# Running a ternary feed-forward inside a state-space scan, on one core

**Trace summary.** One profiled execution on the slowest core, in us unless ns is written; L12 is line 12 of the kernel. 1 busy time (PEld: TensorE's weight loads), 2 busy tenths in 40 slices (PEclk: granted clock), 3 DMA queues, 4 the chain that ended last, 5 costly groups with the idle time before them and its releaser, 6 DMA issues. The chain is left out here.

```text
span 3272.2 us, 38656 instructions
## 1 busy us (share of the span) xinstructions
PE 2256.3 (69%) x11290; PEld 989.9 (30%) x11291; DVE 2192.1 (67%) x2503; ACT 1474.2 (45%) x2562; POOL 907.1 (28%) x709
## 2 busy tenths in 40 slices
PE   7479998999999582699944256464655546443687
PEld 4123332333332172466631012021111112011355
DVE  1677776777773052122243689998898989996777
ACT  3026665667667510122213364554546454542443
POOL 3000000000000002100030465656564656662554
PEclk9569999999999886899976667675766667656799
DMA  5930231122000196100152433434333433431011
GB/s 181 168 139 8 41 38 25 21 38 34 12 12 15 52 254 207 55 31 30 32 175 90 109 97 65 107 74 103 71 90 71 116 84 77 103 78 60 20 39 33
DMA packets 178908, 249.84 MB, mean 76 GB/s; under 512 B 38314, under 2 KB 105482, under 8 KB 177818
## 3 DMA queue, kind: packets, MB, share of 16 engines
q1 hardware_dynamic: 169874, 219.72, 28.5%
q10 hardware_dynamic: 5792, 19.70, 1.5%
q0 software_dynamic: 3072, 8.39, 0.8%
HBM read 175.67 MB, written 72.09 MB: 76 GB/s over the span
## 5 line engine op out<-in xcount | busy, mean ns | idle before, releaser
L435 DVE TENSOR_REDUCE att_mx<-att_mx_ps 128x1 f32<-128x1024 f32 (+5 forms) x704 | 663.2, 978 | 239.7 <-PE att_mx_ps L315 158.5
L400 ACT ACTIVATE att_prob<-att_st_ps 128x512 f32<-128x512 f32 (+3 forms) x1280 | 602.8, 536 | 418.8 <-PE att_st_ps L315 256.1
L1658 POOL TENSOR_TENSOR ssm_drive<-ssm_du_s,ssm_b_sb 128x512 f32<-128x512 f32 x512 | 652.7, 1301 | 368.1 <-DVE ssm_h L1559 350.9
L1559 DVE TENSOR_TENSOR_SCAN ssm_h<-ssm_decay,ssm_carry,ssm_drive 128x512 f32<-128x512 f32 x448 | 548.5, 1270 | 46.1 <-ACT ssm_decay L1474 43.5
L1474 ACT ACTIVATE ssm_decay<-ssm_delta_s,ssm_a_neg 128x512 f32<-128x512 f32 x512 | 346.1, 687 | 333.9 <-DVE ssm_h L1559 316.2
L328 PE MATMUL att_mx_ps<-att_ka,att_qa 96*128 96x512 bf16 (+3 forms) x1280 | 383.8, 376 | 89.1 <-DVE att_mx L435 46.9
L1384 PE MATMUL ssm_c_ps<-ssm_bc,ssmw_sel 96*128 96x512 bf16 x128 | 68.8, 537 | 521.1 <-DVE ssm_hc L1569 521.1
L346 PE MATMUL att_st_ps<-att_qa,att_ka 99*128 99x512 bf16 (+3 forms) x1280 | 392.4, 353 | 27.5 <-ACT att_prob L400 12.0
L771 POOL DMA_INDIRECT sorted_rows<-all_x,all_pos x32 | 31.0, 968 | 1212.0 <-issue 1212.0
L359 PE MATMUL att_acc_ps<-att_prob,att_va 128*32 128x512 f32 (+3 forms) x2560 | 299.1, 541 | 0.0
L1569 DVE TENSOR_TENSOR ssm_hc<-ssm_h,ssm_c_ps 128x2048 f32<-128x2048 f32 x128 | 289.9, 2265 | 1.2 <-DVE ssm_h L1559 1.1
(11 more groups left out here) (208 smaller groups left out, 2865.4 us busy)
## 6 DMA issues: line engine op xcount, KB each, us to landing
ssm_delta_s<-delta_rows SPq DMA_DIRECT2D x128, 256.0 KB, 4.6
ssm_du_s<-du_rows SPq DMA_DIRECT2D x128, 256.0 KB, 7.1
att_qa<-qk_parts SPq DMA_DIRECT2D x48, 256.0 KB, 10.0
moe_w<-in_ew ACTq DMA_DIRECT2D x1, 8192.0 KB, 23.3
ctx_rows<-att_num SPq DMA_DIRECT2D x32, 256.0 KB, 2.0
wo_num<-ctx_rows SPq DMA_DIRECT2D x8, 1024.0 KB, 7.0
wo_inv<-inv_rows SPq DMA_DIRECT2D x32, 256.0 KB, 9.3
moe_w<-in_ew SPq DMA_DIRECT2D x1, 8192.0 KB, 40.7
```

The costliest lines, as they stand in the source:

```text
L400: act.activation(prob[:, e % PRING, c0:SEG], st_ps[:, e % 3, c0:SEG], ACT.Exp, scale=HD ** -0.5).then_inc(exp_done, 1)
L435: dve.tensor_reduce(mx[:, heads[0]:heads[-1] + 1, i, int(t0 > 0)], src, AX.X, ALU.max).then_inc(mx_read, 1)
L1559: dve.tensor_tensor_scan(h[:, k % RING], decay[:, k % DRING], drive[:, k % RING], 0.0 if first else carry[:, k:k + 1], ALU.mult, ALU.add). ...
L1658: pool.tensor_tensor(drive[:, k % RING], du_s[:, c % 2, j], b_sb[:, v, g], ALU.mult).then_inc(drive_done, 1)
```

**Starting point.**

| what | us |
|---|---|
| median of 3 runs | 3273.08 |
| profiled execution, its own time | 3274.06 |
| span of its profile | 3272.2 |
| TensorE busy (69% of the span) | 2256.3 |
| VectorE busy (67%) | 2192.1 |
| ScalarE busy (45%) | 1474.2 |
| GpSimd busy (28%) | 907.1 |
| first scan starts, last scan starts | 1835.0, 2983.3 |

**Computes.**

```python
def _forward(x, W_in, conv_w, conv_b, W_xproj, W_dt, b_dt, A_log, D_param, W_out):
    x_b, z = jnp.split(x @ W_in, 2, axis=-1)              # 256 -> 512 + 512
    xc = _silu(causal_conv4(x_b, conv_w) + conv_b)
    proj = xc @ W_xproj                                   # 16 delta, 16 B, 16 C
    delta = jax.nn.softplus(delta_raw @ W_dt + b_dt)
    A_bar = jnp.exp(delta[..., None] * -jnp.exp(A_log))   # 512 channels x 16 states
    Bx = delta[..., None] * B_in[:, :, None, :] * xc[..., None]
    # along the tokens: h = A_bar*h + Bx;  y = sum_s h*C + D_param*xc
    return (ys * _silu(z)) @ W_out

def _quantize(W):
    gamma = jnp.mean(jnp.abs(W))
    return jnp.clip(jnp.round(W / (gamma + EPS)), -1.0, 1.0)

def _L1_ffn_ref(x, W1, b1, W2, b2):                       # 256 -> 1024 -> 256
    h = jax.nn.relu(x @ _quantize(W1).T + b1)
    return h @ _quantize(W2).T + b2

x = _layernorm(x + _L1_attn_ref(x, ...))
x = _layernorm(x + _L1_ffn_ref(x, ...))
```

**Modification.** The feed-forward becomes steps in the lists of `mamba_phase`. A segment's output is transposed at the end of the next segment's scan, its first four hidden blocks of 128 (and the products of the first two) follow there, and the rest, the sum, the second layernorm and the store run in the scan of the segment after that; for the last two segments these steps run behind the scan. The weights are loaded in the combination phase, made ternary in place as fp32, and multiplied in fp32 without a split. `ffn_phase` goes, and with it a store and a load of 4096 x 256 numbers. To make room, GpSimd writes the drive straight into the buffer of states, where the scan works in place (GpSimd then waits until the states that lay there were multiplied), decay has two PSUM banks instead of four, the sums `y_ps` one instead of two, and B one buffer instead of two. The lists of steps have a new order.

```diff
-DRING = 4
+DRING = 2
...
 SSM_STEPS = {
-    "PE": [(3, "O", 0), (7, "O", 1), (11, "X", 0), (11, "direct", 0), (13, "X", 1), (15, "X", 2), (17, "X", 3), (21, "Z", 0),
-           (23, "Z", 1), (23, "P", 0), (25, "T", 0), (27, "T", 1), (27, "direct", 1), (29, "T", 2), (31, "T", 3),
-           (35, "Z", 2), (37, "Z", 3), (43, "direct", 2), (59, "direct", 3)],
-    "ACT": [(13, "X", 0), (15, "X", 1), (17, "X", 2), (19, "X", 3), (22, "silu", 0), (23, "Z", 0),
-            (25, "Z", 1), (26, "P", 0), (28, "T", 0), (30, "T", 1), (32, "T", 2), (34, "T", 3),
-            (36, "abs", 0), (36, "exp", 0), (37, "Z", 2), (38, "one", 0), (39, "Z", 3), (40, "ln", 0), (42, "silu", 1),
-            (46, "apply", 0)],
-    "DVE": [(2, "skip", 3), (5, "O", 0), (9, "O", 1), (14, "conv", 0), (16, "conv", 1), (18, "skip", 0), (18, "conv", 2),
-            (20, "conv", 3), (26, "P", 0), (29, "LN", 0), (33, "LN", 1), (34, "skip", 1), (42, "soft", 0), (43, "soft", 1),
-            (44, "soft", 2), (50, "skip", 2)],
-    "Pool": [(36, "root", 0), (50, "u", 0), (50, "u", 1), (50, "u", 2), (50, "u", 3)],
+    "PE": [(0, "X", 0), (0, "y", 2), (3, "X", 1), (4, "h", 4), (5, "X", 2), (6, "y", 3), (7, "X", 3), (9, "O", 0), (9, "h", 5),
+           (10, "y", 4), (10, "direct", 0), (12, "O", 1), (13, "h", 6), (14, "y", 5), (17, "P", 0), (19, "h", 7), (20, "y", 6),
+           (24, "T", 0), (24, "T", 1), (26, "direct", 1), (26, "y", 7), (28, "T", 2), (28, "T", 3), (32, "Z", 0),
+           (42, "direct", 2), (44, "Z", 1), (45, "turn", 0), (48, "Z", 2), (51, "h", 0), (52, "Z", 3), (55, "h", 1),
+           (57, "y", 0), (58, "direct", 3), (59, "h", 2), (61, "y", 1), (63, "h", 3)],
+    "ACT": [(2, "relu", 3), (6, "X", 0), (7, "X", 1), (8, "relu", 4), (10, "X", 2), (11, "X", 3), (12, "relu", 5), (14, "silu", 0),
+            (14, "gate", 0), (18, "relu", 6), (22, "P", 0), (22, "relu", 7), (26, "T", 0), (26, "T", 1), (30, "T", 2),
+            (30, "T", 3), (34, "exp", 0), (34, "one", 0), (38, "ln", 0), (42, "apply", 0), (43, "Z", 0), (46, "last", 0),
+            (47, "Z", 1), (50, "turned", 0), (50, "Z", 2), (54, "relu", 0), (55, "Z", 3), (58, "relu", 1), (62, "relu", 2)],
+    "DVE": [(2, "skip", 3), (7, "conv", 0), (8, "conv", 1), (11, "conv", 2), (12, "conv", 3), (13, "O", 0), (16, "O", 1),
+            (17, "LN", 0), (18, "skip", 0), (21, "LN", 1), (23, "P", 0), (28, "F", 0), (29, "F", 1), (34, "skip", 1),
+            (34, "LN2", 0), (38, "LN2", 1), (39, "soft", 0), (40, "soft", 1), (41, "soft", 2), (50, "skip", 2)],
+    "Pool": [(23, "root", 0), (39, "root2", 0), (47, "u", 0), (51, "u", 1), (55, "u", 2), (59, "u", 3)],
 }
-SSM_BEHIND = ("O", "LN", "root", "apply")
-SSM_OWN = ("direct",)
+SSM_BEHIND = ("O", "LN", "root", "apply", "turn", "turned")
+SSM_LATE = ("F", "LN2", "root2", "last")
+SSM_OWN = ("direct", "gate")
+FK_BEHIND = {"h": 4, "relu": 3, "y": 2}
...
-        x2 = s.sb("x2", [P, TPS, D])
+        x2 = [s.sb(f"x2{v}", [P, TPS, D]) for v in range(2)]
...
-        drive = s.sb("drive", [P, RING, SEG])
...
-        b_sb = s.sb("b_sb", [P, 2, GROUP_S, SEG])
+        b_sb = s.sb("b_sb", [P, GROUP_S, SEG])
...
-        y_ps = s.ps("y_ps", [P, 2, SEG])
+        y_ps = s.ps("y_ps", [P, SEG])
+        fy_ps = s.ps("fy_ps", [P, 2, SEG])
...
-            with loop(0, NSEG // 2 - 1) as r:
-                segment(body, engine, r * 2 + 1, 1, True, True)
-                segment(body, engine, r * 2 + 2, 0, True, True)
-            segment(body, engine, NSEG - 1, 1, True, False)
+            segment(body, engine, 0, 0, 0, True)
+            segment(body, engine, 1, 1, 1, True)
+            with loop(1, NSEG // 2 - 1) as r:
+                segment(body, engine, r * 2, 0, 2, True)
+                segment(body, engine, r * 2 + 1, 1, 2, True)
+            segment(body, engine, NSEG - 2, 0, 2, True)
+            segment(body, engine, NSEG - 1, 1, 2, False)
             for _, *x in SSM_STEPS[engine]:
-                if place(x) == "behind":
+                if place(x) == "late":
+                    body.late(x, NSEG - 2, 0)
+                elif place(x) == "behind":
                     body.behind(x, NSEG - 1, 1)
+            for _, *x in SSM_STEPS[engine]:
+                if place(x) == "late":
+                    body.late(x, NSEG - 1, 1)
 
         def place(x):
+            if x[0] in FK_BEHIND:
+                return "behind" if x[1] < FK_BEHIND[x[0]] else "late"
+            if x[0] in SSM_LATE:
+                return "late"
             if x[0] in SSM_BEHIND or x == ["skip", CH - 1]:
                 return "behind"
             return "own" if x[0] in SSM_OWN + ("skip",) else "ahead"
 
-        def segment(body, engine, n, v, behind, ahead):
+        def segment(body, engine, n, v, before, ahead):
             for k in range(UNITS):
                 body.unit(n, v, k, ahead)
                 for at, *x in SSM_STEPS[engine]:
-                    if at == k and place(x) == "behind" and behind:
+                    if at == k and place(x) == "late" and before >= 2:
+                        body.late(x, n - 2, v)
+                    if at == k and place(x) == "behind" and before >= 1:
                         body.behind(x, n - 1, 1 - v)
...
                                 for k in range(CH):
                                     mm = pe.matmul(f_ps[:, a * D:(a + 1) * D], yt[:, k, t * P:(t + 1) * P], w_out[:, k],
                                                    start=(k == 0), stop=(k == CH - 1))
                             mm.then_inc(o_filled, 1)
+                        elif kind == "turn":
+                            pe.wait_ge(ln["out_done"], n * TPS + TPS)
+                            if not (isinstance(n, int) and n == 0):
+                                pe.wait_ge(last_sum, n * 2)
+                            for k in range(KD):
+                                for a in range(TPS):
+                                    mm = pe.transpose(fy_ps[:, k, a * P:(a + 1) * P], x2[v][:, a, k * P:(k + 1) * P], ident_f[:])
+                            mm.then_inc(turn_done, 1)
+                        else:
+                            self.late(x, n, v)
+
+                    def late(self, x, n, v):
+                        kind, c = x
+                        if kind == "h":
+                            if c:
+                                pe.wait_ge(relu_done, n * FK + c)
+                            else:
+                                pe.wait_ge(turned, n + 1)
+                                if not (isinstance(n, int) and n == 0):
+                                    pe.wait_ge(relu_done, n * FK)
+                                else:
+                                    pe.wait_ge(quant, 8)
+                                if not isinstance(n, int) or n < NSEG - 2:
+                                    pe.wait_ge(pre_done, n * CH + 3 * CH)
+                            for k in range(KD):
+                                mm = pe.matmul(g_ps[:], f_w1[:, k, c * P:(c + 1) * P], x3T[:, k], start=(k == 0), stop=(k == KD - 1))
+                            mm.then_inc(up_done, 1)
+                        elif kind == "y":
+                            if c == 0:
+                                pe.wait_ge(turned, n + 1)
+                                for a in range(2):
+                                    pe.matmul(fy_ps[:, a], ones[0:1], f_b2[:], start=True, stop=False)
+                            pe.wait_ge(relu_done, n * FK + c + 1)
+                            for a in range(TPS):
+                                mm = pe.matmul(fy_ps[:, a // 2, (a % 2) * D:(a % 2 + 1) * D], hid[:, c % 2, a * P:(a + 1) * P],
+                                               f_w2[:, c], start=False, stop=(c == FK - 1 and a % 2 == 1))
+                            mm.then_inc(down_done, 1)
 
...
-                        act.wait_ge(scan_done, n * UNITS + k + 1 + RING - DRING)
+                        act.wait_ge(scan_done, n * UNITS + k + 1)
                         act.activation(decay[:, k % DRING], delta_s[:, c % 2, j], ACT.Exp, scale=a_neg[:, k:k + 1]
                                        ).then_inc(decay_done, 1)
...
-                            act.wait_ge(abs_done, n + 1)
-                            act.activation(ex[:], ex[:], ACT.Exp, scale=-1.0).then_inc(exp_done, 1)
+                            act.wait_ge(abs_done, n * CH + CH)
+                            act.activation(ex, ex, ACT.Exp, scale=-1.0).then_inc(exp_done, 1)
                         elif kind == "one":
                             act.wait_ge(exp_done, n + 1)
                             if not first:
-                                act.wait_ge(du_out, n * 16)
-                            act.activation(du[:], ex[:], ACT.Copy, bias=1.0).then_inc(one_done, 1)
+                                for c in range(CH):
+                                    act.wait_ge(du_out[c], n * 16)
...
+                    def own(self, x, n, v):
+                        act.wait_ge(z_copied, n * CH + CH)
```

(146 more changed lines are left out.)

427 lines of the change are left out of this document (111 added, 316 removed).

**Outcome.** Change in run time: +0.45%.

The changed kernel took 3285.03 us (median of 5 runs, 3283.05 to 3288.07) against 3271.32 us for the kernel before (5 runs): a ratio of 1.0045, 95% interval [1.0032, 1.0058]. It is slower by 0.45%, where about 140 us less were forecast.

A forecast was written before the change was run, and what follows sets the result against it. VectorE was taken to bound the kernel in the scan. From 3273 us, 200 saved at the end, plus 35 for VectorE, 8 for ternary weights and 16 for stalls gave 3132, predicted as 3130 us, range 3085 to 3180.

The forecast's parts named there:

- The end: Behind the scan, 287 us of output projection and feed-forward shrink to a tail of about 85 us, saving about 200 us.
- The work added to VectorE: Sums, statistics and small operations add 35 us inside the scan; making weights ternary at the start adds perhaps 8 us.
- TensorE has room: In the scan, TensorE can take about 31 us more per segment, being busy only 388.32 of 736 us.
- The stalls: In the scan, most new steps stand where VectorE multiplies by C; 2 us more per segment allowed, 16 us.
- Two decay banks: In the scan, they leave ScalarE little lead: a 687 ns decay must fit behind a 1270 ns scan.
- The way to end slower: TensorE's 31 us per segment all falls on the scan's path: 248 us more, about 3364 us; slower had chance 0.04.

**Why the prediction was wrong.**

It forecast 3130 us (3085 to 3180), and gave faster a chance of 0.94; the change was slower by 0.45%, at 3285.03 us. The main cause: **TensorE's delta and gate matmuls, and one hidden block, were listed behind the point where TensorE waits for VectorE's multiplication by C, only two to three units ahead of the ScalarE steps that read them; ScalarE works in order, so the decays behind those steps came late and VectorE's scan stood still.** With eight entries of TensorE's list moved by one or two units, and no work removed, the kernel took 3114.63 us, 170 us less than the change and 0.9515 of the kernel before; VectorE's waits for decays fell from 204.5 to 36.7 us.

- *The end.* Forecast: the 287 us behind the scan shrink to about 85 us. Measured: 287.7 to 87.6 us. The size was right, in part by luck. The forecast read the 853 ns of one record of the trace as a whole fp32 matmul, but such a matmul leaves two records (256 for the 128 matmuls of the projections to the channels and the gate). So it priced a hidden block with its product at 3.4 us, which by its own 853 ns should have been 6.8 us. In the last segment's feed-forward TensorE was granted 0.50 of its clock at first and 0.99 after that: its eight blocks took 38.5 us, where 28 were forecast, and the rest of the tail 49.1 us, where 57 were.
- *The work added to VectorE.* Forecast: 35 us in the scan and 8 us at its start. Measured: 64.9 us in the scan and none at the start (the first scan begins 1.3 us earlier). The sums and the second layernorm cost about 38 us, near their price. The other 27 us are mostly old operations that became slower where they now run beside GpSimd's drive, such as the 4-element operations of the first layernorm (171 ns to 1195 ns in one line) and the convolution (911 to 1029 ns: of its 84 operations 41 overlap with GpSimd's work, before 20). A term of the sum sized too small: 35 us for 64.9.
- *TensorE has room.* Forecast: 31 us more per segment fit, since it was busy only half of the time. The price came from the same misreading: in the scan a block with its product kept TensorE busy for about 4.3 us and not 3.4. That it fits held all the same, at 821.4 of 1366.1 us: with the feed-forward's matmuls nearly left out but the order kept, ScalarE still waited 90.3 us for gate and 84.6 us for delta (91.0 and 75.8 with them), and with the feed-forward kept and eight entries moved they were 1.9 and 10.5 us. Leaving them out took 32 of the 149.3 us off VectorE's added idle time; the granted clock fell with it (0.73 to 0.65 in the scan), so the matmuls' own share is not exact.
- *The stalls: the step that failed.* The prediction said that most new steps stand where VectorE multiplies by C and allowed 2 us per segment, 16 us in all. Measured: 149.3 us more idle time, 18.7 us per segment. It had asked whether ScalarE's functions fit between two decays, and not when TensorE could deliver what they read. A place behind the decay of unit 26 looks free, since VectorE multiplies then. But TensorE's step of unit 24 cannot begin before that same multiplication has ended, its own work goes first (0.61 and 1.94 us in the trace), and delta comes behind that: ScalarE waited 6.10 us for it, and VectorE 5.86 us for the next decay. What the prediction did name, table loads and 2048-wide functions, cost 24.9 us before unit 15 in the run with the entries moved.
- *Two decay banks.* The prediction named them as the reason for the stalls that it allowed. By themselves they cost nothing: the kernel before with two banks took 3271.95 us, a ratio of 0.9998 [0.9986, 1.001], and the 170 us came back with two banks in place. From the lists it follows that a decay behind a late step of ScalarE is late with any number of banks; more of them only let ScalarE begin to wait sooner. Four PSUM banks with the new lists were not run. (With the decay in SBUF, four buffers left the stalls before units 27 and 31 at 76.4 us, and two at 53.2 us; both runs had a slower scan, so they only support this.)
- *The way to end slower* was named as TensorE's in-order list holding up the scan, with the right engine, but its price was tied to the added work (248 us; its 3364 us has them in place of the 16 us for stalls, not on top of the 3132). Most of the time was lost to where old work stood, not to how much was added.

The Trainium skill says in "Trainium Architecture — The Big Picture" (Inside one NeuronCore) that each engine has its own instruction stream and that the engines meet only through semaphores. This trace agrees, and shows the price: in one case TensorE stood idle for 10.06 us at a semaphore wait for VectorE, and for the last 5 of them the delta matmuls behind that entry had all that they needed.

Not separated by runs of their own: which share of the 170 us belongs to each of the eight moved entries, and whether moving ScalarE's steps later instead would do as well. By the idle time before the scans, 134 of the 135 us before units 27, 31, 48, 51 and 56 went, and 27 of the 35 us before unit 63. About 25 us before unit 15 remain, behind ScalarE's two SiLU functions (1.9 us each) and two table loads (1.28 us each).

**What to carry to other kernels.**

When steps are spread over engines that each work through a list, check for every step that reads another engine's result when the producer can deliver it: which wait stands ahead of it in the producer's own list, and what stands ahead of it there. A producer's step belongs before a wait that it does not need, not behind it. The deadline of a consumer's step is set by what stands behind it in its own list, and a deeper buffer does not move that deadline (the last point follows from the lists; no run of the new lists with four PSUM banks shows it). When a price is taken from a trace, count how many records one instruction of the program leaves there.

**What the runs showed of the hardware.**

- A scan of 128x512 took a median of 1272 ns with the decay in PSUM and 1640 ns (up to 2398) with it in SBUF, beside GpSimd's product of two SBUF tensors, which went from 1267 to 2178 ns. The kernel with decay in SBUF differed from the changed kernel in that place and in halved feed-forward weights, which neither instruction touches. The Trainium skill, "SBUF — State Buffer" (Who interferes with whom), says that a VectorE instruction with two SBUF inputs contends with a GpSimd instruction that reads SBUF; the runs agree, for the scan too. VectorE's busy time in the scan rose from 1142.1 to 1422.2 us, its idle time fell from 221.7 to 132.7 us, and the kernel took 185 us more.
- The same section names VectorE's tensor_scalar among the operations that can contend with GpSimd, when their operands meet conditions of their own. The trace fits that: a tensor_scalar on 4 elements per partition took 171 ns in the kernel before and 1195 ns after the change, where it falls into GpSimd's run of drives; 1195 ns is close to one of those drives (1267 ns).
- The convolution's operations of 128x512 took a mean of 746 ns in the changed kernel where no work of GpSimd overlapped them (43 of 84), and 1325 ns where some did (41).
- A matmul in fp32 left two records in the trace, one in bf16 a single one: a hidden block's two fp32 matmuls of 512 columns are four records, 3.78 us at a granted clock of 0.50 and 1.88 us at 0.99.
- The scan wrote over its own input at no cost (1268 ns against 1270 ns with a second buffer).
